# Query projections in units of 128 weight columns instead of one head of 96 at a time

## The chip, the cores and the metric

One Trainium2 chip, and the kernel runs on one of its cores. Five engines work from their own instruction streams and wait for each other by semaphores: PE (TensorE, matmuls; PEld is its weight load), ACT (ScalarE), DVE (VectorE), POOL (GpSimd) and SP (SyncE, which here only issues transfers). The metric is the time of one execution on the device in microseconds (us). All values are fp32; matmul operands are kept as a rounded part ("hi") and the remainder ("lo"), and each product is three matmuls.

## The reference

A block of two residual parts on x of 2 x 256 rows by 512. Cut to what matters:

```python
# attention: 16 query heads of 96, 4 key heads, keys = context (512) and x itself (256)
h = layernorm(x)
q = (h @ Wq.T)                                  # (2, 256, 16 * 96)
k, v = hidden @ Wk.T, hidden @ Wv.T             # hidden = concat(context, h), 4 * 96 each
attn = softmax(q @ k.T / sqrt(96))              # four query heads share one key head
x = x + tanh(g_xattn) * (attn @ v) @ Wo.T
# FFN of width 1792, weights = 4-bit codes through a 16-entry table, times a scale per 64
g, u = layernorm(x) @ Wg.T, layernorm(x) @ Wu.T
x = x + tanh(g_ffn) * (silu(g) * u) @ Wd.T
```

## The kernel before

**Stages.** All 512 rows are handled together, transposed (features on partitions). First the context's and x's keys and values are made in 25 units. Then the attention loop runs, then an FFN loop of 14 steps, each with one chunk of 128 hidden features.

**The attention loop** has 64 tiles (16 heads by 4 blocks of 128 rows), 16 tiles to a group of four heads that share a key head. A loop index `it` (a "step" from here on) runs over the tiles, and every engine walks the same steps with its own lag. PE in step `it` does the scores of tile `it` (L446 to L448), the transposes of the probabilities of tile `it` - 3 (L457), at odd steps the product with the values for two tiles (L471), and then what the list `MISC` puts there: query projections and Wo products. ACT evicts the transposed probabilities (`probT_hi`, L600) and the attention output (`oT_hi`, L605), makes the exponentials (`prob`, L613), casts weights to `hi` (`wq_hi` L560, `wo_hi` L564), does one dequantization step of the FFN weights (`code_in`, L553), and evicts a query (`qT_hi`, L538), in this order. DVE makes the row sum's reciprocal, the row maximum (`negmax`, L733), `probT_lo` (L741), `oT_lo`, and then `qT_lo` (L700), for which it waits until ACT has made `qT_hi`. POOL normalizes `prob` (L809), makes `wq_lo` (L793) and `wo_lo`, and ends a dequantized chunk with a product by its scales (L788).

**Queries.** A head's projection is four times three matmuls with 96 columns of weights and 512 rows moving, into bank 7 of PSUM. It is made at the step that `Q_AT` names; its weights are loaded and split at the steps in `WQ_AT`. The tile `qT` holds one group's four heads.

**Dequantization.** Each of the 14 chunks takes eight steps on ACT (`STEPS`), a pass over 128 x 1536 each. `dequant_places` deals the 112 passes out: 13 to the 25 units, one to each attention step except those in `heavy`, four to each FFN step until none is left. `heavy` is every second entry of the query list:

```python
heavy = [it for it, kind, _, _ in misc_items() if kind == "q"][::2]
places += [(("att", it), int(it not in heavy)) for it in range(TILES)]
```

After a chunk's last pass POOL multiplies (L788), and SP stores the chunk, loads the next codes, waits for the store and loads the next scales.

**SP's order.** SP issues one transfer after the other and stands still where one has to wait. In a step it takes the Wq load (`WQ_LOAD`), then the Wo load (`WO_LOAD`, at steps 5, 23, 39, 55), then the transfers of a chunk that ends in that step. ACT casts a Wo block at the steps 9, 10 and 11 of each group of 16.

**FFN loop.** In step m PE makes gate and up (24 matmuls) for chunk m and the down product (12) for chunk m - 1; ACT casts the next chunk's weights, applies silu, does its dequantization passes and asks for the weights of chunk m + 3; POOL makes `wf_lo` (L803) and then a chunk's product, if one ends in m.

Of the kernel before, what the change touches and what calls it, by code (L numbers as in the profile page):

```python
# [5 lines left out]
P = 128  # L6
ROWS, D = 512, 512
# [52 lines left out]
def misc_items():  # L60

    items = [(Q_AT[h], "q", h, 0) for h in range(H)]
    items += [(GT * g + at, "wo", g, r) for g in range(KV - 1) for r, at in enumerate((13, 17, 21, 23))]
    last = GT * (KV - 1)
    items += [(last + at, kind, r, 0) for kind, r, at in (
        ("rw", 0, 13), ("rw", 1, 15), ("x2", 0, 16), ("x2", 1, 17), ("rw", 2, 20), ("rw", 3, 20), ("x2", 2, 20),
        ("x2", 3, 20))]
    return sorted(items, key=lambda item: item[0])  # L70
# [8 lines left out]
TLAG, PLAG = 3, 4  # L79
ITERS = TILES + PLAG  # L80

Q_AT = [-1, -1, 2, 4] + [GT * g + at for g in range(1, KV) for at in (-5, -1, 2, 3)]
WQ_AT = [-1, -1, 0, 1] + [GT * g + at for g in range(1, KV) for at in (-8, -4, -2, 0)]
WQ_SPLIT = {WQ_AT[h]: h for h in range(2, H)}
WQ_LOAD = {WQ_AT[h - 2]: h for h in range(4, H)}
WO_LOAD = {5: 0, **{GT * g + 7: g for g in range(1, KV)}}
WO_SPLIT = {GT * g + 9 + c: (g, c) for g in range(KV) for c in range(OC)}

# [17 lines left out]
def flamingo_block(nc, x, ctx_t, wkv_t, wq_t, wo_t, codes, absmax, g_xattn, g_ffn, weights, out):  # L106
# [9 lines left out]
    with ExitStack() as ctx:  # L116
# [20 lines left out]
        rstd = sb(fixed, "rstd", [P, RT], F32)  # L137
        gates = sb(fixed, "gates", [P, 2], F32)
        gate_tanh = sb(fixed, "gate_tanh", [P, 2], F32)
        negmax = sb(fixed, "negmax", [P, 4], F32)  # L140
        rowsum = sb(fixed, "rowsum", [P, TILES], F32)
        rinv = sb(fixed, "rinv", [P, TILES], F32)
        wq_raw = sb(fixed, "wq_raw", [P, 2, DC, HD], F32)
        wq = [sb(fixed, f"wq_{s}", [P, 2, DC, HD], F32R) for s in ("hi", "lo")]
# [12 lines left out]
        wkv = [sb(early, f"wkv_{s}", [P, DC, 2 * KV * HD], F32R) for s in ("hi", "lo")]  # L157
        early.close()

        qT = [sb(att, f"qT_{s}", [HD, G, ROWS], F32R) for s in ("hi", "lo")]  # L160
        prob = sb(att, "prob", [P, 3, KEYS], F32)
        probT = [sb(att, f"probT_{s}", [P, 2, KT, 2 * P], F32R) for s in ("hi", "lo")]
        oT = [sb(att, f"oT_{s}", [P, OC, ROWS], F32R) for s in ("hi", "lo")]
# [2 lines left out]
        raw.close()  # L166
        wo_lo_part = sb(att, "wo_lo", [P, OC, D], F32R)
        wo = [sb(att, "wo_hi", [P, OC, D], F32R), wo_lo_part]
        xhat2 = sb(att, "xhat2", [P, 2, D], F32)
        att.close()  # L170
        att_kv.close()

# [190 lines left out]
        def _(pe):  # L363
# [6 lines left out]
            def both(pair, *idx):  # L370
                return [t[idx] for t in pair]
# [12 lines left out]
            def misc(n):  # L384
                _, kind, i, part = MISC[n]
                if n:
                    pe.wait_ge(misc_free, n)
                else:
                    pe.wait_ge(unit_lo, UNITS.index(X_T[-1]) + 1)
                o = bank[:, 7, :]  # L390
                if kind == "q":
                    pe.wait_ge(wq_lo, i + 1)
                    for c in range(DC):
                        mm = three(bank[0:HD, 7, :], both(wq, ALL, i % 2, c, ALL), both(xT, ALL, c, ALL),
                                   c == 0, c == DC - 1)
                elif kind == "x2":
                    pe.wait_ge(xhat_done, RT + i + 1)
                    for c in range(DC):
                        mm = pe.transpose(bank[:, 7, bass.ts(c, P)], xhat2[:, i % 2, bass.ts(c, P)], ident[:, :])
                else:  # L400
                    g, r = (i, part) if kind == "wo" else (KV - 1, i)
                    if r == 0:
                        pe.wait_ge(wo_lo, OC * (g + 1))
                    done = pieces_before((GT * g + GT // B * (r // 2 + 1)) // 2)
                    for c in range(OC):
                        pe.wait_ge(o_lo, done - (OC - 1 - c))
                        mm = three(o, both(oT, ALL, c, bass.ts(r, P)), both(wo, ALL, c, ALL), c == 0, c == OC - 1)
                mm.then_inc(misc_done, 1)
# [27 lines left out]
            def scores(t):  # L436
                h, r = tile_at(t)
                b, kv = r // 2, h // G
                if r == 0:
                    pe.wait_ge(misc_free, NM["q", h, 0] + 1)  # L440
                if t < 2:
                    pe.wait_ge(unit_lo, NU - 1 + t)
                if t >= 2:
                    pe.wait_ge(exp_done, t - 1)
                s = 2 * (t % 2)
                for o, keys in ((bank[:, s, :], slice(0, 512)), (bank[:, s + 1, 0:KEYS - 512], slice(512, KEYS))):  # L446
                    mm = three(o, both(qT, ALL, h % G, bass.ts(r, P)), both(kT, ALL, kv, b, keys), True, True)
                mm.then_inc(scores_done, 1)  # L448

            def transposes(t):  # L450
# [73 lines left out]
        def _(act):  # L524
# [7 lines left out]
            def misc(n):  # L532
                _, kind, i, part = MISC[n]
                if kind in ("wo", "rw"):
                    return
                act.wait_ge(misc_done, n + 1)
                if kind == "q":
                    act.mul(qT[0][:, i % G, :], bank[0:HD, 7, :], SCALE).then_inc(misc_hi, 1)  # L538
                else:
                    (hi, _), src = row_place(i)  # L540
                    act.copy(hi, src).then_inc(misc_hi, 1)
# [103 lines left out]
        def _(dve):  # L645
# [39 lines left out]
            def misc(n):  # L685
# [11 lines left out]
                    return  # L697
                dve.wait_ge(misc_hi, Q_HI[n] + 1)
                if kind == "q":
                    dve.scalar_tensor_tensor(out=qT[1][:, i % G, :], in0=bank[0:HD, 7, :], scalar=SCALE,  # L700
                                             in1=f32(qT[0][:, i % G, :]), op0=ALU.mult,
                                             op1=ALU.subtract).then_inc(misc_free, 1)
                else:
                    (hi, lo), src = row_place(i)
                    dve.tensor_tensor(lo, src, f32(hi), ALU.subtract).then_inc(misc_free, 1)
# [169 lines left out]
```

## Time and profile before

| | |
|---|---|
| median of 3 runs | 491.22 us (491.1 to 493.0) |
| the profiled execution | 491.32 us |
| its span, first to last instruction | 489.4 us |
| PE busy | 446.1 us, 91% |
| PE weight loads | 380.0 us, 78% |
| ACT busy | 365.7 us, 75% |
| DVE busy | 266.8 us, 55% |
| POOL busy | 227.4 us, 46% |
| mean granted clock of PE | 0.979 of 2.4 GHz |

The attention loop's first scores start at 74.25 us and the FFN's first full gate product at 370.08. A row of the timeline has the start in us from the span's start, the duration in us, the engine, the line, the instruction with what it writes and reads, its size, and in brackets the idle time of its engine just before it with what ended that idle time. Matmuls overlap each other, so the distance of two starts tells their cost, and not the duration of one.

### The profile page before, as it was taken

The page shows a single profiled execution, that of the slowest core. Times are in us where ns is not written, and L with a number is a line of the kernel's source. Part 1 is how long each engine was busy: PE and PEld are TensorE (multiplying, and loading weights), DVE is VectorE, ACT ScalarE, POOL GpSimd, SP SyncE. Part 2 cuts the span into 40 slices and gives each one's busy share as a digit, 9 for nine tenths or more (in the row PEclk, how much of TensorE's full clock was granted, in tenths as well). Part 3 has the DMA queues.
Part 4 walks back from the last instruction along what each step waited for, and adds up shares of the span by engine and source line. Part 5 has one row for each costly group of instructions (what it writes and reads, how often), then busy time and mean ns, then how long its engine had stood idle before and what let it go on. Part 6 is the DMA issues. An engine that isn't in the chain of part 4 may idle for free.

```text
span 489.4 us, 6687 instructions
## 1 busy us (share of the span) xinstructions
PE 446.1 (91%) x2492; PEld 380.0 (78%) x2492; DVE 266.8 (55%) x481; ACT 365.7 (75%) x545; POOL 227.4 (46%) x131
## 2 busy tenths in 40 slices
PE   4996998988999979999989999979768999999897
PEld 4975886877887868888878888867657888888675
DVE  4545534666665665566666556667754534542523
ACT  5419978899986888877898968897529999999200
POOL 0001023656842656643485544392418565865530
PEclk9997997999999998999999999999999999999989
DMA  7881061250530260160170060160315989783302
GB/s 225 280 169 36 1 193 32 100 175 1 172 71 1 77 199 1 52 191 0 45 232 16 2 194 0 66 190 5 129 31 181 230 269 264 243 195 136 129 2 86
DMA packets 14320, 56.53 MB, mean 116 GB/s; under 512 B 2000, under 2 KB 4048, under 8 KB 14288
## 3 DMA queue, kind: packets, MB, share of 16 engines
q1 hardware_dynamic: 12272, 45.10, 30.4%
q10 hardware_dynamic: 2016, 11.01, 7.3%
q8 instruction: 20, 0.33, 0.3%
q14 instruction: 12, 0.10, 0.1%
HBM read 44.04 MB, written 12.06 MB: 115 GB/s over the span
## 4 chain that ended last, share of the span: by engine, by line
PE 62%; ACT 13%; DMA 8%; DVE 6%; issue 4%; POOL 3%; SPq 2%; ACTq 0%; DVEq 0%; POOLq 0%
PE bank L366 19%; PE bank L368 18%; PE bank L367 18%; PE bank L457 7%; ACT code_in L553 5%; DMA wq_raw<-in_wq_t 4%; ACT prob L613 3%; DMA ffn_weights<-scale_in 2%; ACT probT_hi L600 1%; POOL scale_in L788 1%; POOL wf_lo L803 1%; DMA wo_raw<-in_wo_t 1%; DVE probT_lo L741 1%; SPq L314 1%; DMA ctx_raw<-in_ctx_t 1%
## 5 line engine op out<-in xcount | busy, mean ns | idle before, releaser
L553 ACT ACTIVATE code_in<-code_in 128x1536 f32<-128x1536 f32 (+1 forms) x112 | 166.0, 1486 | 1.0
L809 POOL TENSOR_TENSOR prob<-prob,rinv 128x768 f32<-128x768 f32 x64 | 93.7, 1467 | 72.2 <-DVE rinv L727 72.0
L741 DVE TENSOR_TENSOR probT_lo<-bank,probT_hi 128x384 fp32r<-128x384 f32 x128 | 65.0, 549 | 34.3 <-ACT probT_hi L600 34.3
L457 PE MATMUL bank<-ident,prob 128*128 128x128 f32 x384 | 55.9, 281 | 16.5 <-DVE probT_lo L741 15.6
L600 ACT CAST probT_hi<-bank 128x384 fp32r<-128x384 f32 x128 | 54.8, 483 | 20.2 <-PE bank L457 20.2
L803 POOL TENSOR_TENSOR wf_lo<-wf_raw,wf_hi 128x1536 fp32r<-128x1536 f32 x14 | 49.6, 3541 | 41.7 <-ACT wf_hi L578 41.7
L788 POOL TENSOR_TENSOR scale_in<-code_in,scale_in 128x1536 f32<-128x1536 f32 x14 | 50.1, 3579 | 34.4 <-ACT code_in L553 34.4
L733 DVE TENSOR_REDUCE negmax<-bank 128x1 f32<-128x768 f32 x64 | 60.9, 951 | 3.1 <-PE bank L368 2.7
L613 ACT ACTIVATE prob<-bank,negmax 128x768 f32<-128x768 f32 x64 | 58.0, 906 | 4.3 <-DVE negmax L733 3.9
L457 PEld LDWEIGHTS bank<-ident,prob 128*128 128x128 f32 x384 | 42.3, 141 | 23.5 <-issue 17.5
L366 PE MATMUL bank<-probT_hi,v 128*96 128x256 f32 x192 | 56.6, 295 | 1.1 <-DVE probT_lo L741 1.1
L368 PE MATMUL bank<-probT_hi,v 128*96 128x256 f32 x192 | 54.0, 281 | 0.0
L367 PE MATMUL bank<-probT_lo,v 128*96 128x256 f32 x192 | 53.7, 280 | 0.0
L366 PE MATMUL bank<-xT_hi,wf_hi 128*128 128x512 f32 (+1 forms) x120 | 46.5, 387 | 5.3 <-POOL wf_lo L803 3.8
L366 PE MATMUL bank<-kT_hi,qT_hi 96*128 96x512 f32 (+1 forms) x128 | 46.7, 364 | 1.9 <-DVE kT_lo L714 1.4
L756 DVE TENSOR_TENSOR hid<-bank,sg 128x512 f32<-128x512 f32 x14 | 9.7, 692 | 68.2 <-PE bank L368 57.9
L368 PE MATMUL bank<-xT_hi,wf_lo 128*128 128x512 f32 (+1 forms) x120 | 46.3, 385 | 0.0
L367 PE MATMUL bank<-xT_lo,wf_hi 128*128 128x512 f32 (+1 forms) x120 | 46.1, 384 | 0.0
L367 PE MATMUL bank<-kT_lo,qT_hi 96*128 96x512 f32 (+1 forms) x128 | 44.1, 344 | 0.0
L368 PE MATMUL bank<-kT_hi,qT_lo 96*128 96x512 f32 (+1 forms) x128 | 43.7, 342 | 0.0
L793 POOL TENSOR_TENSOR wq_lo<-wq_raw,wq_hi 128x384 fp32r<-128x384 f32 x16 | 16.2, 1013 | 37.8 <-ACT wq_hi L560 37.7
L366 PEld LDWEIGHTS bank<-probT_hi,v 128*96 128x96 f32 x192 | 31.5, 164 | 1.3 <-issue 1.3
(99 smaller groups left out, 930.4 us busy)
## 6 DMA issues: line engine op xcount, KB each, us to landing
code_in<-in_codes SPq DMA_DIRECT2D x14, 768.0 KB, 5.6
scale_in<-in_absmax SPq DMA_DIRECT2D x28, 384.0 KB, 5.7
ffn_weights<-scale_in SPq DMA_DIRECT2D x14, 768.0 KB, 4.0
wf_raw<-ffn_weights ACTq DMA_DIRECT2D x14, 768.0 KB, 4.9
wq_raw<-in_wq_t SPq DMA_DIRECT2D x16, 192.0 KB, 2.4
wo_raw<-in_wo_t SPq DMA_DIRECT2D x4, 768.0 KB, 5.4
ctx_raw<-in_ctx_t SPq DMA_DIRECT2D x8, 256.0 KB, 4.9
wkv_raw<-in_wkv_t SPq DMA_DIRECT2D x4, 384.0 KB, 4.2
```

What stands on the lines that cost most here:

```text
L366: pe.matmul(o, a[0], b[0], start=first, stop=False)
L367: pe.matmul(o, a[0], b[1], start=False, stop=False)
L368: return pe.matmul(o, a[1], b[0], start=False, stop=last)
L457: mm = pe.transpose(bank[:, 4 + k, bass.ts(j, P)], prob[:, t % 3, bass.ts(3 * k + j, P)], ident[:, :])
L553: act.activation(src.bitcast(F32), src if j == 0 else src.bitcast(F32), ACT.Prelu, bias=bias, scale=scale, alpha=alpha).then_inc(bent, 1)
L600: act.copy(hi, src).then_inc(pt_hi, 1)
L613: act.activation(prob[:, it % 3, :], bank[:, s:s + 2, :].rearrange("p a n -> p (a n)")[:, 0:KEYS], ACT.Exp, bias=negmax[:, it % 4:it % 4 + 1],
L733: dve.tensor_reduce(negmax[:, it % 4:it % 4 + 1], bank[:, s:s + 2, :].rearrange("p a n -> p (a n)")[:, 0:KEYS], AX.X, ALU.max, negate=True ...
L741: dve.tensor_tensor(lo, src, f32(hi), ALU.subtract).then_inc(pt_lo, 1)
L788: pool.tensor_tensor(scale_in[:, i % 2, :], code_in[:, i % HELD, :].bitcast(F32), scale_in[:, i % 2, :], ALU.mult).then_inc(w_ready, 1)
L803: pool.tensor_tensor(wf[1][:, m % 3, :], wf_raw[:, m % 2, :], f32(wf[0][:, m % 3, :]), ALU.subtract).then_inc(wf_lo, 1)
L809: pool.tensor_tensor(prob[:, (it - 1) % 3, :], prob[:, (it - 1) % 3, :], rinv[:, it - 1:it].to_broadcast([P, KEYS]), ALU.mult).then_inc(no ...
```

## The change

Queries are projected in units of 128 weight columns. Unit j of a group's three (`OC` = 3) holds the 96 columns of head j and 32 columns of the group's fourth head, in the way in which the keys are already stored; the host lays Wq out so. There are 12 units (`QU`) instead of 16 projections, so `Q_AT`, `WQ_AT`, `WQ_SPLIT` and `WQ_LOAD` have three entries to a group. A unit leaves PSUM in two pieces, rows 0 to 95 into the head's place in `qT` and rows 96 to 127 into a third of the fourth head's place, by ACT and then DVE as before. The fourth head's place alternates between two slots (`query_slot`), and `qT` has five instead of four. Some small tiles move to another region of SBUF, and `xhat2` shares the memory of `wq_raw`. Since `heavy` is made from the query list, it changes too: steps 2, 15, 27, 34 and 47 instead of 2, 11, 18, 27, 34, 43 and 50, which moves the dequantization passes.

```diff
-    items = [(Q_AT[h], "q", h, 0) for h in range(H)]
+    items = [(Q_AT[u], "q", u, 0) for u in range(QU)]
...
-Q_AT = [-1, -1, 2, 4] + [GT * g + at for g in range(1, KV) for at in (-5, -1, 2, 3)]
-WQ_AT = [-1, -1, 0, 1] + [GT * g + at for g in range(1, KV) for at in (-8, -4, -2, 0)]
+Q_AT = [-1, -1, 2] + [GT * g + at for g in range(1, KV) for at in (-5, -1, 2)]
+WQ_AT = [-1, -1, 0] + [GT * g + at for g in range(1, KV) for at in (-8, -4, -1)]
...
-        qT = [sb(att, f"qT_{s}", [HD, G, ROWS], F32R) for s in ("hi", "lo")]
+        qT = [sb(att, f"qT_{s}", [HD, G + 1, ROWS], F32R) for s in ("hi", "lo")]
...
+        def query_slot(h):
+            return h % G if h % G < OC else OC + h // G % 2
+
+        def query_pieces(u):
+            g, j = divmod(u, OC)
+            pieces = ((slice(0, HD), slice(0, HD), j), (slice(HD, P), bass.ts(j, P - HD), query_slot(G * g + OC)))
+            return [(qT[0][at, s, :], qT[1][at, s, :], bank[rows, 7, :]) for rows, at, s in pieces]
...
-                        mm = three(bank[0:HD, 7, :], both(wq, ALL, i % 2, c, ALL), both(xT, ALL, c, ALL),
+                        mm = three(o, both(wq, ALL, i % 2, c, ALL), both(xT, ALL, c, ALL),
                                    c == 0, c == DC - 1)
...
-                    pe.wait_ge(misc_free, NM["q", h, 0] + 1)
+                    pe.wait_ge(misc_free, NM["q", kv * OC + min(h % G, OC - 1), 0] + 1)
...
-                    act.mul(qT[0][:, i % G, :], bank[0:HD, 7, :], SCALE).then_inc(misc_hi, 1)
+                    for hi, _, src in query_pieces(i):
+                        ins = act.mul(hi, src, SCALE)
+                    ins.then_inc(misc_hi, 1)
...
-                    dve.scalar_tensor_tensor(out=qT[1][:, i % G, :], in0=bank[0:HD, 7, :], scalar=SCALE,
-                                             in1=f32(qT[0][:, i % G, :]), op0=ALU.mult,
-                                             op1=ALU.subtract).then_inc(misc_free, 1)
+                    for hi, lo, src in query_pieces(i):
+                        ins = dve.scalar_tensor_tensor(out=lo, in0=src, scalar=SCALE, in1=f32(hi), op0=ALU.mult,
+                                                       op1=ALU.subtract)
+                    ins.then_inc(misc_free, 1)
```

Three places show what moves. On ACT in step 11, before (`wo_hi` is the cast of the third Wo block, `code_in` a dequantization pass):

```order
L605 CAST oT_hi<-bank 32x256 x3
L613 ACTIVATE prob,rowsum<-bank,negmax 128x768
L564 CAST wo_hi<-wo_raw 128x512
L538 ACTIVATE qT_hi<-bank 96x512
L600 CAST probT_hi<-bank 128x3x128 x2
```

and now:

```order
L619 CAST oT_hi<-bank 32x256 x3
L627 ACTIVATE prob,rowsum<-bank,negmax 128x768
L578 CAST wo_hi<-wo_raw 128x512
L567 ACTIVATE code_in<-code_in 128x1536
L551 ACTIVATE qT_hi<-bank 96x512
L551 ACTIVATE qT_hi<-bank 32x512
L614 CAST probT_hi<-bank 128x3x128 x2
```

A dequantization pass stands ahead of the query's eviction, and the eviction is two instructions. On SP around the third Wo load (`wo_raw`, step 39), before (`ffn_weights` is the store of a chunk, `code_in` and `scale_in` the loads behind it):

```order
L303 DMA wq_raw<-in_wq_t 128x384
L351 DMA wo_raw<-in_wo_t 128x1536
L320 DMA ffn_weights<-scale_in 128x1536
L308 DMA code_in<-in_codes 128x1536
L314 DMA scale_in<-in_absmax 64x1536 x2
L303 DMA wq_raw<-in_wq_t 128x384 x2
```

and now:

```order
L315 DMA wq_raw<-in_wq_t 128x512
L332 DMA ffn_weights<-scale_in 128x1536
L320 DMA code_in<-in_codes 128x1536
L326 DMA scale_in<-in_absmax 64x1536 x2
L363 DMA wo_raw<-in_wo_t 128x1536
L315 DMA wq_raw<-in_wq_t 128x512
```

The Wo load has moved from ahead of a chunk's store to behind it, since that chunk ends in step 38 instead of 39. On POOL at the end of the attention loop, from step 63 on, before (`rough` belongs to the second layer norm, `prob` is the last tile's normalization, `wf_lo` the first FFN chunk):

```order
L780 TENSOR_TENSOR rough<-vareps,neghalf 128x1
L809 TENSOR_TENSOR prob<-prob,rinv 128x768
L803 TENSOR_TENSOR wf_lo<-wf_raw,wf_hi 128x1536
L780 TENSOR_TENSOR rough<-vareps,neghalf 128x1 x2
L803 TENSOR_TENSOR wf_lo<-wf_raw,wf_hi 128x1536
L788 TENSOR_TENSOR scale_in<-code_in,scale_in 128x1536
```

and now:

```order
L795 TENSOR_TENSOR rough<-vareps,neghalf 128x1
L803 TENSOR_TENSOR scale_in<-code_in,scale_in 128x1536
L824 TENSOR_TENSOR prob<-prob,rinv 128x768
L818 TENSOR_TENSOR wf_lo<-wf_raw,wf_hi 128x1536
L795 TENSOR_TENSOR rough<-vareps,neghalf 128x1 x2
L818 TENSOR_TENSOR wf_lo<-wf_raw,wf_hi 128x1536 x2
```

The product of a chunk has moved from the first FFN step to step 63, ahead of the last tile's normalization.

## Rows read from the trace of the kernel before

**Rows 1.** The page's busy time, share of the span and instructions of each engine

```profile
PE 446.1 (91%) x2492; PEld 380.0 (78%) x2492; DVE 266.8 (55%) x481; ACT 365.7 (75%) x545; POOL 227.4 (46%) x131
```

**Rows 2.** Groups by line and shape: xcount | busy us, mean ns | idle before

```profile
L600 ACT CAST probT_hi<-bank 128x384 fp32r<-128x384 f32 x128 | 54.8, 483 | 20.2 <-PE bank L457 20.2
...
L700 DVE SCALAR_TENSOR_TENSOR qT_lo<-bank,qT_hi 96x512 fp32r<-96x512 f32 x16 | 11.0, 687 | 33.2 <-ACT qT_hi L538 33.2
...
L538 ACT ACTIVATE qT_hi<-bank 96x512 fp32r<-96x512 f32 x16 | 9.4, 590 | 8.5 <-PE bank L368 8.4
...
L714 DVE TENSOR_TENSOR kT_lo<-bank,kT_hi 32x512 fp32r<-32x512 f32 x9 | 6.2, 694 | 0.1
...
L587 ACT CAST kT_hi<-bank 32x512 fp32r<-32x512 f32 x9 | 5.2, 579 | 0.1
```

**Rows 3.** Timeline, query projection of step 11 and the two steps behind it

```profile
118.51 0.40 PE L366 MATMUL bank<-xT_hi,wq_hi 128*96 128x512 f32 x1
...
119.21 0.40 PE L366 MATMUL bank<-kT_hi,qT_hi 96*128 96x512 f32 x1
...
120.04 0.69 DVE L700 SCALAR_TENSOR_TENSOR qT_lo<-bank,qT_hi 96x512 fp32r<-96x512 f32 x1 [1.28 <-ACT qT_hi L538]
...
122.26 0.92 PE L457 MATMUL bank<-ident,prob 128*128 128x128 f32 x6
```

**Rows 4.** Timeline, transposes of step 17, behind the projection of step 15

```profile
138.69 0.93 PE L457 MATMUL bank<-ident,prob 128*128 128x128 f32 x6
```

**Rows 5.** Timeline, query of step 19 and the transposes of step 21

```profile
155.57 0.58 ACT L538 ACTIVATE qT_hi<-bank 96x512 fp32r<-96x512 f32 x1
...
157.71 1.01 DVE L741 TENSOR_TENSOR probT_lo<-bank,probT_hi 128x384 fp32r<-128x384 f32 x2
...
158.40 0.92 PE L457 MATMUL bank<-ident,prob 128*128 128x128 f32 x6 [0.75 <-DVE probT_lo L741]
```

**Rows 6.** Timeline, the chunk of step 21 and the second Wo

```profile
164.21 3.49 POOL L788 TENSOR_TENSOR scale_in<-code_in,scale_in 128x1536 f32<-128x1536 f32 x1 [3.66 <-ACT code_in L553]
...
179.60 0.62 ACT L564 CAST wo_hi<-wo_raw 128x512 fp32r<-128x512 f32 x1 [1.39 <-DMA wo_raw<-in_wo_t]
...
182.70 1.43 PE L457 MATMUL bank<-ident,prob 128*128 128x128 f32 x6 [3.02 <-DVE probT_lo L741]
```

**Rows 7.** Timeline, the pass of step 38, the third Wo, transposes of step 43

```profile
237.22 1.50 ACT L553 ACTIVATE code_in<-code_in 128x1536 f32<-128x1536 f32 x1
...
248.81 0.61 ACT L564 CAST wo_hi<-wo_raw 128x512 fp32r<-128x512 f32 x1
...
251.90 0.92 PE L457 MATMUL bank<-ident,prob 128*128 128x128 f32 x6 [1.52 <-DVE probT_lo L741]
```

**Rows 8.** Timeline, the last tile's normalization and its transposes

```profile
344.42 1.47 POOL L809 TENSOR_TENSOR prob<-prob,rinv 128x768 f32<-128x768 f32 x1
...
348.09 0.92 PE L457 MATMUL bank<-ident,prob 128*128 128x128 f32 x6
```

**Rows 9.** Timeline, FFN: passes of step 1, POOL behind them, PE's steps 3 and 12

```profile
375.92 6.04 ACT L553 ACTIVATE code_in<-code_in 128x1536 f32<-128x1536 f32 x4
...
383.40 3.53 POOL L803 TENSOR_TENSOR wf_lo<-wf_raw,wf_hi 128x1536 fp32r<-128x1536 f32 x1 [4.29 <-ACT wf_hi L578]
386.89 3.71 POOL L788 TENSOR_TENSOR scale_in<-code_in,scale_in 128x1536 f32<-128x1536 f32 x1
...
387.62 0.40 PE L366 MATMUL bank<-xT_hi,wf_hi 128*128 128x512 f32 x1
...
464.99 0.50 PE L366 MATMUL bank<-xT_hi,wf_hi 128*128 128x512 f32 x1 [2.27 <-POOL wf_lo L803]
```

**Rows 10.** Stretches of 3.4 us: busy us of each engine, granted clock (PEclk), DMA

```profile
182.80:186.20 3.40, 3.40 (x17) 3.40 (x18) 1.92 (x5) 3.08 (x6) 2.56 (x3) 0.50 0.00 0
...
466.10:469.50 3.40, 3.40 (x10) 2.61 (x9) 0.00 (x0) 0.00 (x0) 3.17 (x1) 0.50 0.00 0
```

**Rows 11.** Timeline, the first two Wq casts

```profile
37.41 0.97 ACT L560 CAST wq_hi<-wq_raw 128x384 fp32r<-128x384 f32 x2 [10.87 <-DMA wq_raw<-in_wq_t]
```

More of the change, by code:

```diff
@@ L20 @@
 OC = G * HD // P
+QU = KV * OC
 F32 = mybir.dt.float32
@@ L80 @@
 ITERS = TILES + PLAG
-Q_AT = [-1, -1, 2, 4] + [GT * g + at for g in range(1, KV) for at in (-5, -1, 2, 3)]
-WQ_AT = [-1, -1, 0, 1] + [GT * g + at for g in range(1, KV) for at in (-8, -4, -2, 0)]
-WQ_SPLIT = {WQ_AT[h]: h for h in range(2, H)}
-WQ_LOAD = {WQ_AT[h - 2]: h for h in range(4, H)}
+Q_AT = [-1, -1, 2] + [GT * g + at for g in range(1, KV) for at in (-5, -1, 2)]
+WQ_AT = [-1, -1, 0] + [GT * g + at for g in range(1, KV) for at in (-8, -4, -1)]
+WQ_SPLIT = {WQ_AT[u]: u for u in range(2, QU)}
+WQ_LOAD = {WQ_AT[u - 2]: u for u in range(4, QU)}
 WO_LOAD = {5: 0, **{GT * g + 7: g for g in range(1, KV)}}
@@ L139, in flamingo_block @@
         gate_tanh = sb(fixed, "gate_tanh", [P, 2], F32)
[L140 to L144, printed above, removed]
+        wq_raw = sb(fixed, "wq_raw", [P, 2, DC, P], F32)
+        wq = [sb(fixed, f"wq_{s}", [P, 2, DC, P], F32R) for s in ("hi", "lo")]
         code_in = sb(fixed, "code_in", [P, HELD, FW], I32)
@@ L158, in flamingo_block @@
         early.close()
-        qT = [sb(att, f"qT_{s}", [HD, G, ROWS], F32R) for s in ("hi", "lo")]
+        qT = [sb(att, f"qT_{s}", [HD, G + 1, ROWS], F32R) for s in ("hi", "lo")]
+        negmax = sb(att, "negmax", [P, 4], F32)
+        rowsum = sb(att, "rowsum", [P, TILES], F32)
+        rinv = sb(att, "rinv", [P, TILES], F32)
         prob = sb(att, "prob", [P, 3, KEYS], F32)
@@ L168, in flamingo_block @@
         wo = [sb(att, "wo_hi", [P, OC, D], F32R), wo_lo_part]
-        xhat2 = sb(att, "xhat2", [P, 2, D], F32)
+        xhat2 = wq_raw.rearrange("p i c n -> p i (c n)")
         att.close()
@@ L446, in scores @@
                 for o, keys in ((bank[:, s, :], slice(0, 512)), (bank[:, s + 1, 0:KEYS - 512], slice(512, KEYS))):
-                    mm = three(o, both(qT, ALL, h % G, bass.ts(r, P)), both(kT, ALL, kv, b, keys), True, True)
+                    mm = three(o, both(qT, ALL, query_slot(h), bass.ts(r, P)), both(kT, ALL, kv, b, keys), True, True)
                 mm.then_inc(scores_done, 1)
@@ L854 @@
         "wkv_t": np.concatenate([spread(a["L0_xattn_Wk"].reshape(KV, HD, D)).reshape(KV * HD, D).T, a["L0_xattn_Wv"].T], axis=1).reshape(DC, P, 2 * KV * HD),
-        "wq_t": a["L0_xattn_Wq"].T.reshape(DC, P, H, HD).transpose(2, 1, 0, 3).reshape(H, P, DC * HD),
+        "wq_t": spread(a["L0_xattn_Wq"].reshape(KV, G, HD, D)).reshape(QU, P, DC, P).transpose(0, 3, 2, 1).reshape(QU, P, DC * P),
         "wo_t": spread(a["L0_xattn_Wo"].T.reshape(KV, G, HD, D)).transpose(0, 2, 1, 3).reshape(KV, P, OC * D),
```

## The prediction

> **What bounds the kernel now.** I read the page's busy shares first. PE is busy for 91% of the span, its weight loads for 78%, ACT for 75% [rows 1]. So the projections that the change saves look as if they would come back whole. An average over stages can't decide that, so I then followed the 64 steps of the attention loop in the timeline, engine by engine, and looked at each step for who is late. The loop has two kinds of stretch. Where a step holds neither a query projection nor a Wo product, ACT is late (a dequantization step, called a bend below, of 1.5 us sits in nearly every one) and PE waits for probT_lo: 1.52 us ahead of the transposes at 251.90 [rows 7]. Where a step holds one, PE runs through without idle time, but only just: the transposes at 122.26 and 138.69 follow a projection by one step, carry no idle time, and need probT_lo, which stands on DVE behind qT_lo, which waits for ACT's qT_hi [rows 3, 4]. The eviction chain of a query and PE are level there. That is the place where the change adds work.
>
> **Projections removed.** Three matmuls of a projection start 0.70 us apart from the next work (118.51 to 119.21) [rows 3], so twelve take 2.8 us; a column of 128 instead of 96 weights adds none, as the moving side stays at 512 columns. The four units fewer stand at steps 4, 19, 35 and 51: 11.2 us of PE time. What comes back is less, since another chain ends next. At step 19 ACT goes from its bend at 155.57 to qT_hi; without it, probT_hi starts there, its first half takes 0.48 [rows 2], probT_lo then starts at about 156.08 instead of 157.71 and the transposes at 156.75 instead of 158.40 [rows 5]. So ACT's bend is next, and the gain is **1.65 us at each of steps 19, 35, 51**. At step 4 the neighbours are bound by ACT, and step 2's query is evicted in two pieces (below), which takes most back: I take 0.45, between 0 and 1.9. Together −5.4.
>
> **Evictions in two pieces.** A unit leaves the bank as 96 rows and as 32 rows, ACT then DVE, and DVE starts when ACT has done both. A 32-row piece costs what a 96-row piece does: 579 ns on ACT and 694 on DVE in the key projections, against 590 and 687 for the queries [rows 2]. So the chain grows by 0.6 + 0.7 = 1.3 us. The Trainium skill (ScalarE: Activation LUTs, Rules for kernel authors) counts an activation by elements along the free side, about 0.3 us plus 0.83 ns each; that would be an estimated 0.72 us for the piece, the same idea and a little more. At steps 15, 27, 31 and 47 nothing covers it, since PE has no idle time one step on [rows 4]; step 31 also gets the Wq cast of step 30, +0.25. **+5.45**. At step 18, 34 and 50 it lies beside ACT's idle time and costs nothing. Bounds: 0 if hidden, 5.45 if not; I take the upper, which rows 4 speak for.
>
> **Bends moved.** The steps without a bend are every second query's. With three per group they become 2, 15, 27, 34, 47; steps 11, 18, 43 and 50 gain a bend, 15 and 47 lose one. At 15 and 47 ACT had slack, so nothing is gained; at 18 and 50 ACT is idle. At steps 11 and 43 ACT is the late one: the bend of 1.5 us (6.04 for four [rows 9]), less overlap, puts qT_hi 1.3 later, and the second pieces 1.3 more. DVE already waited 1.28 for qT_hi there [rows 3]. **+2.6 twice, +5.2.**
>
> **Stores, and the weights queued behind them.** Two bends earlier means that each dequantized chunk ends earlier: in steps 11, 20, 29, 38, 46, 55, 63 instead of 12, 21, 30, 39, 48, 57 and the first FFN step. Behind a chunk's end SP waits for POOL's product, stores, waits for the store, loads scales. A Wo load written behind that waits with it. Today that hits the second Wo: POOL's product starts at 164.21, and the Wo cast can't start before 179.60, 15.4 us later; ACT waits 1.39 and PE 3.02 us [rows 6]. PE's usual gap there is 1.52 [rows 7], and the clock then fell to 1.2 GHz for 3.4 us [rows 10], in which PE was busy throughout and did half. With the chunk ending at step 20 this goes: −1.5 −1.5 = −3.0. But the third Wo, today loaded ahead of the chunk of its step 39, now stands behind the chunk of step 38. The bend of step 38 ends at 238.72; 0.14 + 15.4 later is 254.25; ACT is ready for the cast at 248.81 [rows 7]. **ACT waits 5.4 us**, PE with it, nearly 7 us in all, and the clock should fall again: 1.7 if for 3.4 us of PE-bound work, of which step 43's bend hides some; I take 0.75. +6.15 −3.0 = **+3.15**.
>
> **The end of attention and the FFN.** The product of step 63's chunk (3.5 us) stands on POOL ahead of the normalization at 344.42, which then ends at 349.4 instead of 345.89; the transposes at 348.09 [rows 8] move by **+1.25**, and nothing covers it, since the FFN waits for these rows. In the FFN the last chunk is stored before its weights are asked for: PE's wait of 2.27 us at 464.99 [rows 9] and the slow 3.4 us behind it [rows 10] go, −4.0. Instead a chunk now ends with the fourth bend of an odd step. In FFN step 1 that is 381.96; product 3.7, then wf_lo 3.5, to 389.2, where PE wants it at 387.62 [rows 9]: +1.6. At four later odd steps 12 matmuls (2.8), the gate's activation (0.6), four bends (6.0), the product and wf_lo come to 16.7 us in a row, against 16.8 for two steps of 36 matmuls each; with the small gaps between them I add 0.3 at each, between 0 and 0.5. **−1.2** in all.
>
> **The start.** Two Wq transfers are a third larger and the last in a queue that ACT waits 10.87 us for, and two casts of 512 instead of 384 follow [rows 11]: +0.35, between 0 and 0.6.
>
> **The sum.** −5.4 + 5.45 + 5.2 + 3.15 + 1.25 − 1.2 + 0.35 = +8.8. It is made on the profiled execution, 491.32 us (span 489.4 and 1.9 around it), 0.1 above the median of 491.22: **500.0 us**, 1.8% slower.
>
> **Rivals.**
> PE is the bound and the rest rides beside it. Then four projections give back 11.2 and, at steps 21, 37 and 53, the gaps of 0.75 [rows 5], and neither pieces nor bends cost anything: 8.0 + 8.1 + 2.6 better than forecast, **481**. Its place is the step behind each projection; it decides if ACT and DVE end a query at least 1.3 us before PE's next transposes. For it speaks the 91%; against it the rows without idle time, where the chain ends level with PE [rows 3, 4]. The Trainium skill (Trainium Kernel Development and Optimization, Best Practices) asks for tiles of 128 partitions always, which is this rival's rule. It also calls matmul busy time a bad measure and takes weight loads (Perfetto Trace Analysis, Identifying the Most-Contended Engine); by that PE at 78% and ACT at 75% [rows 1] are level, which is why this rival gets a tenth and no more.
> The third Wo is not late (its transfer runs faster without neighbours, or the steps between are longer): 6.15 less, **493.9**. Against it: the same chain took 15.4 us at step 21, and 10.1 us lie between 238.72 and 248.81 [rows 6, 7].
> The two pieces are hidden at all six exposed steps: 8.05 less, **492**. Rows 3 and 4 speak against it.
> The clock falls behind the new waits of 2.6 us at steps 13 and 45 too, as it did behind 2.27 [rows 9, 10], 1.7 each: **503.5**. For it: that row; against: 1.52 left it high.
>
> **How the numbers follow.** Forecast 0.55, PE-bound 0.10, Wo in time 0.15, pieces hidden 0.10, clock 0.10. The range leaves out the PE-bound case, half of the hidden pieces and half of the clock: 491.5 to 503.5. A measurement here tells about 0.5% from no change, 488.8 to 493.7. Faster: the PE-bound case and a little of the hidden pieces, 0.12. Same: most of the hidden pieces and nearly half of the Wo case, 0.15. Slower: 0.73.
>
> **What would show it.** ACT idle some 5 us ahead of the third Wo cast, PE idle near 7 us at step 43 with a low clock behind it, and no wait ahead of the second. Idle time of about 1.3 us ahead of the transposes at steps 17, 33 and 49, and 2.6 at step 13. The transposes of step 21 only 1.65 us closer to step 18 than now. No wait of PE near the FFN's end, one of 1.6 us in its third step. If PE's idle time in attention shrinks instead, the PE-bound rival holds; if the third Wo lands before ACT asks, that one.

## The result, and the profile after

| | before | after |
|---|---|---|
| median of 4 runs each | 491.16 us (490.94 to 493.0) | 514.91 us (510.39 to 516.19) |
| ratio, 95% interval | | 1.0459 (1.0390 to 1.0527) |
| profiled execution, span | 491.32, 489.4 | 510.39, 508.6 |
| mean granted clock | 0.979 | 0.959 |

The change costs 4.6%, where 1.8% were forecast. The profiled execution of after is the fastest of its four; what is read below explains its 19.1 us, and not the further 4.5 to the median. Ratios leave out executions over 1.5% above the fastest of their kernel, while medians count all; two of the traces below, of the third Wo ahead and of two more steps without a bend, are of such executions.

The page of after, busy time of each engine and granted clock in 40 slices, beside [rows 1]:

```profile
PE 442.1 (87%) x2444; PEld 381.9 (75%) x2444; DVE 268.8 (53%) x489; ACT 369.9 (73%) x549; POOL 225.4 (44%) x127
...
PEclk9997998899989999999978998999888999999999
```

PE is busy 4.0 us less, for 48 matmuls fewer, in a longer span: what was added is idle time and low clock. The steps tell where. A stretch goes from the first score of its first step to the first score of the step behind its last; PE's idle time in it stands in brackets:

| stretch | before | after | change | forecast |
|---|---|---|---|---|
| start to the first score | 74.25 | 73.06 | -1.2 | +0.35 |
| steps 2 to 5 | 16.46 (0) | 16.21 (1.42) | -0.25 | -0.45 |
| 11 to 14 | 18.09 (1.53) | 20.83 (4.37) | +2.74 | +2.6 |
| 15 to 17 | 14.81 (0) | 17.98 (1.69) | +3.17 | +1.3 |
| 19 to 21, 35 to 37 | 30.41 (1.50) | 27.19 (3.27) | -3.22 | -3.3 |
| 51 to 53 | 15.20 (0.75) | 15.18 (1.64) | 0 | -1.65 |
| 27 to 30 | 21.10 (3.02) | 19.56 (3.12) | -1.54 | -1.7 |
| 31 to 33 | 14.81 (0) | 16.68 (1.93) | +1.87 | +1.55 |
| 43 to 46 | 18.08 (1.52) | 29.17 (9.82) | +11.09 | +8.75 |
| 47 to 49 | 14.85 (0) | 16.44 (1.69) | +1.59 | +1.3 |
| step 63 to the FFN's first matmul | 24.33 | 29.28 | +4.95 | +1.25 |
| FFN, to PE's last matmul | 127.39 | 127.07 | -0.3 | -1.2 |

The steps not listed, and the end behind PE's last matmul, sum to +0.3. Four places of after follow, from the timeline. First the query of step 15, where [rows 4] had no idle time:

```profile
137.22 1.20 ACT L551 ACTIVATE qT_hi<-bank 96x512 fp32r<-96x512 f32 x2 [1.04 <-PE bank L380]
...
138.46 1.39 DVE L715 SCALAR_TENSOR_TENSOR qT_lo<-bank,qT_hi 96x512 fp32r<-96x512 f32 x2 [3.22 <-ACT qT_hi L551]
...
139.88 0.16 DVE L742 RECIPROCAL rinv<-rowsum 128x1 f32<-128x1 f32 x1
...
140.13 1.47 POOL L824 TENSOR_TENSOR prob<-prob,rinv 128x768 f32<-128x768 f32 x1 [2.57 <-DVE rinv L742]
...
141.65 0.92 PE L469 MATMUL bank<-ident,prob 128*128 128x128 f32 x6 [1.69 <-POOL prob L824]
```

The two pieces take 1.20 on ACT and 1.39 on DVE, as forecast (the merged rows show only the larger shape). The reciprocal stands behind them on DVE, POOL's normalization behind the reciprocal, PE behind that. In before this chain was already level with PE: the normalization ends at 138.78, and PE's transposes start at 138.69 [rows 4], as near as POOL's rough spans tell:

```profile
137.31 1.47 POOL L809 TENSOR_TENSOR prob<-prob,rinv 128x768 f32<-128x768 f32 x1 [3.86 <-DVE rinv L727]
```

Then the third Wo, which answers to [rows 7]:

```profile
240.56 3.52 POOL L803 TENSOR_TENSOR scale_in<-code_in,scale_in 128x1536 f32<-128x1536 f32 x1 [2.28 <-ACT code_in L567]
...
244.11 0.33 SPq L332 DMA_DIRECT2D ffn_weights<-scale_in  x1
...
248.19 1.11 SPq L326 DMA_DIRECT2D scale_in<-in_absmax  x2
249.35 0.58 SPq L363 DMA_DIRECT2D wo_raw<-in_wo_t  x1
...
256.11 0.62 ACT L578 CAST wo_hi<-wo_raw 128x512 fp32r<-128x512 f32 x1 [5.46 <-DMA wo_raw<-in_wo_t]
...
259.21 1.51 PE L469 MATMUL bank<-ident,prob 128*128 128x128 f32 x6 [7.10 <-DVE probT_lo L756]
```

SP issues the Wo load 8.8 us after the product began, behind the store and the scales. Product to cast takes 15.55, ACT waits 5.46, PE 7.10: all three as forecast (15.4, 5.4, nearly 7). The end of attention, beside [rows 8]:

```profile
358.63 3.49 POOL L803 TENSOR_TENSOR scale_in<-code_in,scale_in 128x1536 f32<-128x1536 f32 x1
...
358.95 3.19 DVE L684 TENSOR_TENSOR newton<-rough 128x1 f32<-128x1 f32 x1
...
362.06 1.48 POOL L824 TENSOR_TENSOR prob<-prob,rinv 128x768 f32<-128x768 f32 x1
...
362.17 1.39 DVE L685 SCALAR_TENSOR_TENSOR newton<-newton,vareps 128x1 f32<-128x1 f32 x1
...
364.99 1.11 PE L411 MATMUL bank<-ident,wq_raw 128*128 128x128 f32 x4 [3.25 <-DVE xT_lo L720]
```

An operation on 128 x 1 numbers lasts 3.19 us and ends when POOL's product ends; the next lasts 1.39 and ends with POOL's normalization. They make the row norm (`newton`, `rstd`) for which PE's transposes wait (of `xhat2`, which shares the memory of `wq_raw`). From step 63 to the FFN PE is idle for 7.81 us instead of 5.34, and its clock is at half for 6.8 us, where before had full clock: of the +4.95 about half is idle time and half is work at the low clock. Last that clock, by windows (length, PE busy with its matmuls counted, granted clock, DMA share and GB/s):

```profile
142.80:146.20 3.40, 3.40 (x18) 0.50 0.00 0
255.40:262.30 6.90, 3.09 (x15) 0.51 0.07 25
272.50:275.90 3.40, 3.40 (x18) 0.50 0.00 0
310.00:313.50 3.50, 3.50 (x19) 0.51 0.02 5
364.70:371.50 6.80, 5.83 (x26) 0.50 0.92 258
```

The second begins within the wait of 7.10 (step 43), the others at the end of or behind those of 1.69 (step 17), 2.72 (45), 1.11 (53) and 3.25 (the end of attention). Before had one such window in the loop behind its first six steps, at 182.8 [rows 10]. In those six both kernels had the low clock too, before from 77.0 to 83.8, after from 77.9 to 81.3 and from 88.2 to 91.6.

### The profile page after: what moved, and what is told of

It is laid out like the page before. It is cut to its first block, busy times and chain, and to the rows that moved or that the text cites. A ratio compares the mean times of both kernels' runs of the same rounds, so it can differ in the third digit from the quotient of the medians.

```text
span 508.6 us, 6587 instructions
## 1 busy us (share of the span) xinstructions
PE 442.1 (87%) x2444; PEld 381.9 (75%) x2444; DVE 268.8 (53%) x489; ACT 369.9 (73%) x549; POOL 225.4 (44%) x127
## 4 chain that ended last, share of the span: by engine, by line
PE 57%; ACT 17%; DVE 8%; DMA 7%; issue 5%; POOL 4%; SPq 2%; ACTq 0%; DVEq 0%; POOLq 0%
PE bank L378 17%; PE bank L380 17%; PE bank L379 17%; ACT code_in L567 6%; PE bank L469 6%; DMA wq_raw<-in_wq_t 3%; ACT prob L627 3%; ACT probT_hi L614 2%; POOL prob L824 2%; ACT qT_hi L551 2%; POOL scale_in L803 1%; DMA wo_raw<-in_wo_t 1%; ACT oT_hi L619 1%; DVE probT_lo L756 1%; DVE qT_lo L715 1%
## 5 line engine op out<-in xcount | busy, mean ns | idle before, releaser
L469 PE MATMUL bank<-ident,prob 128*128 128x128 f32 x384 | 57.8, 287 | 33.4 <-DVE probT_lo L756 23.4
L469 PEld LDWEIGHTS bank<-ident,prob 128*128 128x128 f32 x384 | 43.9, 145 | 40.1 <-issue 19.5
L614 ACT CAST probT_hi<-bank 128x384 fp32r<-128x384 f32 x128 | 55.0, 484 | 13.6 <-PE bank L469 13.4
L378 PE MATMUL bank<-probT_hi,v 128*96 128x256 f32 x192 | 59.7, 311 | 0.7 <-DVE probT_lo L756 0.7
L379 PE MATMUL bank<-probT_lo,v 128*96 128x256 f32 x192 | 56.8, 296 | 0.0
L380 PE MATMUL bank<-probT_hi,v 128*96 128x256 f32 x192 | 56.3, 293 | 0.0
L378 PEld LDWEIGHTS bank<-probT_hi,v 128*96 128x96 f32 x192 | 33.8, 176 | 1.0 <-issue 1.0
L619 ACT CAST oT_hi<-bank 96x256 fp32r<-96x256 f32 (+1 forms) x48 | 17.6, 366 | 23.2 <-PE bank L380 22.7
```

Source lines behind the costliest of these rows:

```text
L378: pe.matmul(o, a[0], b[0], start=first, stop=False)
L379: pe.matmul(o, a[0], b[1], start=False, stop=False)
L380: return pe.matmul(o, a[1], b[0], start=False, stop=last)
L469: mm = pe.transpose(bank[:, 4 + k, bass.ts(j, P)], prob[:, t % 3, bass.ts(3 * k + j, P)], ident[:, :])
L614: act.copy(hi, src).then_inc(pt_hi, 1)
```

## The experiments

**Each half alone.** The first kernel is after with the old places of the bends; the second is before with the new ones.

```diff
-    heavy = [it for it, kind, _, _ in misc_items() if kind == "q"][::2]
+    heavy = [2, 11, 18, 27, 34, 43, 50]      # units alone, in after
+    heavy = [2, 15, 27, 34, 47]              # bends alone, in before
```

> The changed kernel with the bends at the places of the kernel before (no bend in steps 2, 11, 18, 27, 34, 43, 50): the query units alone. My theory (the change costs time through the query's eviction chain, the moved bends with the Wo load behind them, and POOL's product in step 63, each followed by low clock): projections -5.4, second pieces 1.3 at each of steps 11, 15, 27, 31, 43 and 47 (+7.8), cast +0.25, start +0.35, so +3 over the kernel before: 494, up to 498 with low clock behind some of the waits. The second Wo is waited for as before, the third is not, and the end of attention stands as before. Rival (PE is the bound and the moved bends alone cost): 480 to 485.

> The kernel before with the bends of the changed kernel (none in steps 2, 15, 27, 34, 47), its queries still heads of 96 rows: the moved bends alone. My theory: +1.3 at each of steps 11 and 43, second Wo -3.0, third Wo late by 5.4 to 7 with low clock behind it, the end of attention +5 as in the changed kernel, FFN -0.4 to -1.2: 8 to 12 over the kernel before, 499 to 503. Rival (the units are a gain and the bends cost it all): 512 or more. Rival (the units cost it all): 491.

Units alone 502.58, ratio 1.0228 (1.0149 to 1.0307); bends alone 501.65, 1.0239 (1.0183 to 1.0295). The excesses, 2.28 and 2.39 per cent, sum to 4.67, and after's is 4.59: within their intervals they add up. The PE-bound rival is refuted, since the units by themselves are a loss. They cost more than I expected (13 against 3 to 7): PE's idle time at steps 17, 33 and 49 is 1.93 to 1.95 where 1.3 was expected, low clock follows two of them, and the wait for the second Wo is 4.21 instead of before's 3.02. Timeline of the units alone, step 17, and its clock by windows:

```profile
142.41 0.92 PE L469 MATMUL bank<-ident,prob 128*128 128x128 f32 x6 [1.93 <-POOL prob L824]
```

```profile
143.30:146.80 3.50, 3.50 (x19) 0.51 0.00 0
```

With the bends alone step 11 costs 1.29 (1.3 expected), the second Wo gives back 3.02 (3.0), the stretch from step 43 costs 8.94 and the end of attention 7.4, with the clock at half for 10.2 and 13.7 us there. Timeline of both:

```profile
248.98 0.62 ACT L564 CAST wo_hi<-wo_raw 128x512 fp32r<-128x512 f32 x1 [5.35 <-DMA wo_raw<-in_wo_t]
...
252.08 1.51 PE L457 MATMUL bank<-ident,prob 128*128 128x128 f32 x6 [7.00 <-DVE probT_lo L741]
...
348.13 3.48 POOL L788 TENSOR_TENSOR scale_in<-code_in,scale_in 128x1536 f32<-128x1536 f32 x1
...
348.45 3.18 DVE L670 TENSOR_TENSOR newton<-rough 128x1 f32<-128x1 f32 x1
```

**The third Wo ahead of its chunk.**

```diff
-WO_LOAD = {5: 0, **{GT * g + 7: g for g in range(1, KV)}}
+WO_LOAD = {5: 0, 23: 1, 38: 2, 55: 3}
```

> The changed kernel with the third Wo load written at step 38 ahead of that step's chunk on SP's queue, instead of step 39 behind it. My theory (the load stands behind the chunk's product and store, and ACT waits for it): the wait of 5 us ahead of the third Wo cast goes, PE's idle time at step 43 falls from 7.1 to between 1.5 and 2.8, and the low clock at 255 to 262 goes: 6 to 8 below the changed kernel, 504 to 508. Rival (the eviction chain of step 43's query is as late by itself): within 2 of the changed kernel.

510.52, 1.0331 (1.0223 to 1.0439), 1.3 points better than after, though the intervals overlap, and not the 504 to 508 expected. Steps 43 to 46, all at full clock here, fall from 29.17 to 20.80, by 8.4, so the late Wo with the clock behind it is worth that and not 6.15. In its timeline the load goes first and PE's wait is 1.53:

```profile
250.80 0.33 SPq L363 DMA_DIRECT2D wo_raw<-in_wo_t  x1
251.24 0.37 SPq L332 DMA_DIRECT2D ffn_weights<-scale_in  x1
...
260.75 0.92 PE L469 MATMUL bank<-ident,prob 128*128 128x128 f32 x6 [1.53 <-DVE probT_lo L756]
```

**The product of step 63, moved twice.** First behind POOL's normalization, then behind `wf_lo` of the FFN's first chunk:

```diff
-                multiply(("att", it))
+                if it != TILES - 1:
+                    multiply(("att", it))
+                if it == TILES:                 # first run; in the second at TILES + 2, behind split_wf(0)
+                    multiply(("att", TILES - 1))
```

> The changed kernel with POOL's product of the chunk that ends in step 63 issued one step later, behind the normalization of the last tile. My theory (the product holds back both POOL's normalization and the small VectorE operations of the row normalization): the VectorE operation of 3.19 us is at 0.2 to 1.2 again and the end of attention shortens by 3.3 to 5: 507 to 511. Rival (the product only delays POOL's normalization, as the prediction has it): 1.25 shorter, 513 to 514. Rival (the product was covered): no change.

> The changed kernel with POOL's product of the chunk that ends in step 63 issued three and a half steps later, behind wf_lo of the first FFN chunk, where VectorE's row normalizations are past or still ahead. My theory (a VectorE operation that reads only SBUF stands still while POOL's product runs; the run before this one, in which the product came right behind POOL's normalization, moved the wait from one small operation to the next and gained nothing): no small VectorE operation at the end of attention lasts over 1.2 us, and the stretch from step 63 to the first FFN matmul is 3.3 to 5 shorter than the changed kernel's 29.3, that is 24.3 to 26: 507 to 511 with the start and the clock as in the changed kernel. Rival (the end of attention is late for another reason, such as bends or stores): the stretch stays at 29.

The first gained nothing: 512.61, 1.0447 (1.0374 to 1.0519), the stretch 29.40. Its timeline shows why:

```profile
362.69 1.17 DVE L684 TENSOR_TENSOR newton<-rough 128x1 f32<-128x1 f32 x1
...
363.80 3.46 POOL L803 TENSOR_TENSOR scale_in<-code_in,scale_in 128x1536 f32<-128x1536 f32 x1
363.89 3.38 DVE L685 SCALAR_TENSOR_TENSOR newton<-newton,vareps 128x1 f32<-128x1 f32 x1
```

The wait has moved to the next DVE operation that meets the product. In the second run the stretch is 24.05, before's 24.33 and 5.2 below after's; 507.59, 1.0279 (1.0197 to 1.0362):

```profile
361.31 1.17 DVE L684 TENSOR_TENSOR newton<-rough 128x1 f32<-128x1 f32 x1
362.51 0.16 DVE L685 SCALAR_TENSOR_TENSOR newton<-newton,vareps 128x1 f32<-128x1 f32 x1
362.70 0.16 DVE L687 SCALAR_TENSOR_TENSOR rstd<-newton,rough 128x1 f32<-128x1 f32 x1
...
371.02 3.50 POOL L803 TENSOR_TENSOR scale_in<-code_in,scale_in 128x1536 f32<-128x1536 f32 x1
```

So the 5 us at the end of attention come from DVE being held while POOL's product runs, and not from POOL's queue: PE's idle time falls from 7.81 to 5.02, and the low clock behind it, worth the other 2.4, is gone too. The Trainium skill (SBUF — State Buffer, section SBUF: two separate sides) has the rule: a DVE operation with two inputs in SBUF and a GpSimd operation that reads SBUF exclude each other for a whole instruction. The rows agree: 3.19, 3.18 and 3.38 beside a product, 0.16 alone; `probT_lo`, which reads PSUM and one SBUF tile, keeps its 0.55 inside a product.

**The 32-row pieces one step later.**

```diff
-                    for hi, _, src in query_pieces(i):
+                    for hi, _, src in query_pieces(i)[:1 if i >= 2 else 2]:
 ...             # step it, behind the exponential (and alike on DVE, which then frees the bank):
+                for _, kind, u, _ in [m for m in MISC if m[0] == it - 1 and m[1] == "q" and m[2] >= 2]:
+                    hi, _, src = query_pieces(u)[1]
+                    act.mul(hi, src, SCALE).then_inc(piece_hi, 1)
```

> The changed kernel with each unit's 32-row piece (ACT and DVE) one step later, behind that step's probability evictions; the bank is free again before its next use. My theory (the second pieces stand in the chain at the transposes one step on): the idle time of 1.7 to 1.95 at steps 17, 33 and 49 goes to 0 to 0.4, at steps 13, 29 and 45 it falls by 0.6 to 1.3, and low clock behind these goes where it was: 7 to 11 below the changed kernel, 504 to 508. Rival (ACT's work per stretch decides, not the chain): the same idle time comes one step later, and the time stays within 3 of the changed kernel.

513.17, 1.0390 (1.0305 to 1.0475): the theory held where it spoke, and the time did not fall. Idle time is 0 at step 17, 0.37 at 33, 0 at 49, and 1.5 to 1.7 less at 11 to 14, 27 to 30 and 43 to 46. But PE now waits at steps 20, 36 and 52, with low clock behind it: 3.58 in steps 19 to 21 instead of 1.64, which last 16.83 instead of 13.59:

```profile
160.03 0.59 ACT L632 ACTIVATE qT_hi<-bank 32x512 fp32r<-32x512 f32 x1
...
160.65 0.70 DVE L769 SCALAR_TENSOR_TENSOR qT_lo<-bank,qT_hi 32x512 fp32r<-32x512 f32 x1 [1.08 <-ACT qT_hi L632]
...
161.41 0.80 PE L378 MATMUL bank<-kT_hi,qT_hi 96*128 96x512 f32 x1 [3.58 <-DVE qT_lo L769]
```

The third head's scores start two steps behind its projection and wait for the unit's release, so there both pieces have to be early.

**Idle time of PE filled**, in after and then, with more places, in the kernel with the third Wo ahead:

```diff
+FILL = {13: 19, 17: 11, 29: 10, 33: 13, 43: 50, 45: 18, 49: 11}
+FILL = {13: 19, 17: 11, 21: 7, 29: 10, 33: 13, 37: 7, 43: 10, 45: 19, 49: 11, 53: 7}    # second run
 ...
+                for _ in range(FILL.get(it, 0)):
+                    pe.matmul(bank[0:HD, 6, 2 * P:4 * P], v[:, 0, 0, 0:HD], v[:, 0, 1:3, 0:P], start=True, stop=True)
```

> The changed kernel with matmuls of no use in TensorE's idle time at steps 13, 17, 29, 33, 43, 45 and 49 (10 to 50 matmuls of 256 columns at each, 0.13 us each by the values' rows, ended 0.2 to 0.5 before the wait does), into a part of a bank that nobody reads. My theory (low clock follows idle time of TensorE, and costs about 1.5 for each 3.4 us): no low clock from step 13 to step 53, against five windows of 3.4 us there in the changed kernel (two of them in one piece), and these steps are 6 to 8 shorter. Rival (the low clock comes at its own times, not from the idle time): as many windows as before, the same time or a little over.

> The changed kernel with the third Wo load ahead of the chunk of step 38, as in an earlier run, and with matmuls of no use in TensorE's idle time at steps 13, 17, 21, 29, 33, 37, 43, 45, 49 and 53, so that no idle time of over 0.6 is left there. In the first run with such matmuls six of seven filled idle times had no low clock behind them, but it stayed behind the three of 1.1 and more that were left. My theory (low clock follows idle time of TensorE of over about 1): no low clock from step 13 to step 54, against three windows there in the kernel with this Wo load and nothing filled, so 4.5 to 6 less in these steps. Rival (low clock comes at its own times): two windows or more there, and no gain.

The first: 512.35, 1.0366 (1.0278 to 1.0455), no certain gain. None of the six idle times that were filled to 0.6 or less had low clock behind it (in after those of steps 17 and 45 had). It stayed at step 43, where Wo came later still than the matmuls lasted, and came behind the 1.1 us of steps 37 and 53. Timeline of step 43:

```profile
254.66 6.00 PE L502 MATMUL bank<-v 128*96 128x256 f32 x50
260.38 0.62 ACT L583 CAST wo_hi<-wo_raw 128x512 fp32r<-128x512 f32 x1 [7.02 <-DMA wo_raw<-in_wo_t]
...
263.49 0.87 PE L470 MATMUL bank<-ident,prob 128*128 128x128 f32 x3 [2.83 <-DVE probT_lo L761]
```

In the second, 501.53, 1.0201 (1.0155 to 1.0247), there is no low clock in 192 us; steps 13 to 53 are 5.7 shorter than in the trace without the matmuls, and the loop 4.2, as the clock fell at step 61, where nothing was filled. The ratio's interval overlaps with that of the run without them. Windows over steps 13 to 53, with the matmuls and then without:

```profile
117.00:309.00 192.00, 184.75 (x1225) 1.00 0.26 79
```

```profile
122.00:317.00 195.00, 174.46 (x1094) 0.96 0.26 78
```

That the fall follows the idle time, and does not come at its own times, is shown by counting places in all traces. Idle time of 2.5 to 2.8 at steps 13 and 45, of 1.7 to 1.95 at 17, 33 and 49 and of 1.1 at 21, 37 and 53 had a fall in 20 of 45 cases where nothing was filled, and in none of 16 where it was.

**A version that gains.** All remedies in one; then the third unit's pieces both early again; then two more steps without a bend; then filled idle time. The base and the step to the second:

```diff
+    heavy = [2, 11, 12, 27, 28, 43, 44]
+WO_LOAD = {5: 0, 21: 1, 39: 2, 55: 3}
 # second: LATER = [u for u in range(OC, QU) if u % OC < 2] in place of i >= 2
 # third: heavy = [2, 11, 12, 19, 27, 28, 35, 43, 44]
 # fourth: second, with FILL = {7: 5, 9: 6, 11: 9, 21: 7, 27: 9, 37: 7, 43: 9, 53: 7, 59: 9, 61: 10}
```

> All remedies in one: query units, the 32-row pieces one step later, no bend in steps 2, 11, 12, 27, 28, 43, 44 (so that the chunks end in steps 13, 21, 31, 39, 49, 57 and the first FFN step, none in 63), second Wo load ahead of the chunk of step 21 and third ahead of that of step 39. My theory: against the kernel before, projections -1.6 at each of steps 19, 35 and 51 (-4.8), second Wo wait -3.0, idle at steps 13, 29, 45 by up to -1.5 each from the bend taken out of the step ahead, end of attention and FFN as before, low clock in at most two windows: 480 to 485 where the kernel before has 490. Rival (the eviction chain still decides at steps 17, 33, 49): 488 to 492.

> As the run with all remedies, but only the first two units of a group evict their 32-row piece a step later; the third, whose query the step after next asks for, evicts both at once as in the changed kernel. In that run TensorE stood 3.58 idle ahead of the scores of steps 20, 36 and 52, since these scores wait for the release of the third unit's bank, and 2.98 at steps 2 to 6. My theory: steps 19 to 22, 35 to 38 and 51 to 54 come back to 13.6 each (from 17.9, 18.4 and 16.9) and steps 2 to 6 to 16.2 (from 19.1): 15 less than that run's 495.5 to 497, so 480 to 484, 1.5 to 2 per cent faster than the kernel before. Rival (the low clock moves to other idle times and takes half of it): 487 to 490.

> As the run beside it, with two more steps without a bend, 19 and 35. There the bend stands between the exponential and the probability eviction that TensorE waits 1.1 for at steps 21 and 37. My theory: 1.1 to 1.6 less at each, with two low-clock windows less likely: 2 to 5 less than the run beside it, 476 to 481. Rival (the bends cost as much again in the FFN, which then holds 44 of them instead of 42, or the wait for the third unit stays): within 1.

> The fastest version so far (two of three small pieces later, seven steps without a bend, both Wo loads ahead of their chunks), with matmuls of no use in TensorE's idle time at steps 7, 9, 11, 21, 27, 37, 43, 53, 59 and 61 (5 to 10 of 256 columns each, ended 0.2 to 0.6 before the wait does). My theory (low clock follows idle time of over about 1, and filled idle time has none behind it): its two low-clock windows in the loop, behind steps 37 and 53, go; 2 to 4 less than the run without them, 484 to 486, 1.2 to 1.7 per cent faster than the kernel before. Rival (the matmuls of no use delay the evictions' consumers as much as the clock gives): within 1 of the run without them.

| | us | ratio to before | loop, steps 0 to 62, in its trace |
|---|---|---|---|
| before | 492.1 to 492.9 beside them | | 260.2 |
| all remedies | 497.23 | 1.0094 (1.0054 to 1.0133) | 268.5 |
| third unit early | 487.76 | 0.9916 (0.9878 to 0.9955) | 256.8 |
| two more steps | 492.27 | 1.0001 (0.9974 to 1.0028) | 253.7 |
| filled | 485.54 | 0.9876 (0.9828 to 0.9924) | 252.2 |

The first missed for the reason of the run with late pieces. The second gains 0.8%, about half of what was expected, since low clock came back behind steps 37 and 53. The third won 3.1 in the loop of its trace, and in all lost 0.85 points to the second, so more was lost outside the loop. The place that its trace shows is the FFN, which now held 44 bends: PE's wait for `wf_lo` near its end, 2.31 in the second version, was 5.12. That the two more bends did it was not tested. Timelines of the second and the third:

```profile
464.00 0.50 PE L379 MATMUL bank<-xT_hi,wf_hi 128*128 128x512 f32 x1 [2.31 <-POOL wf_lo L828]
```

```profile
471.56 0.79 PE L379 MATMUL bank<-xT_hi,wf_hi 128*128 128x512 f32 x1 [5.12 <-POOL wf_lo L828]
```

The fourth has the lowest median, 1.2% ahead of before, as expected; its interval overlaps with the second's. Its loop is 4.6 shorter than the second's: 3.1 at steps 35 to 37 and 51 to 53, where idle time was filled and the clock kept, and 1.4 in steps 2 to 5, where nothing was filled and the low clock of the second (79.6 to 86.5) did not come. Windows over 270 us, from the first steps of its loop to the start of the FFN, and the same of the second:

```profile
80.00:350.00 270.00, 255.22 (x1681) 1.00 0.28 88
```

```profile
84.00:354.00 270.00, 246.85 (x1588) 0.98 0.28 87
```

One rival was not run: before's heads of 96 with the same loads, bends and filling. How much of the 0.8 to 1.2% the units themselves bring stays open; the second Wo in time was worth 3.0 us with before's heads, in the run with the bends alone.

## Why the prediction fell short

- **Projections removed, -1.65 at each of steps 19, 35, 51: right.** -1.60 and -1.62; at 51 low clock took it back (the same stretch is 13.6 in runs without it). PE does wait in between: 0.53 ahead of the scores of step 21, for ACT's exponential, which the prediction had not seen.
- **Evictions in two pieces, +1.3 uncovered: the place was right, the size too small, the way partly wrong.** PE's idle time was 1.69 to 1.95. The prediction sent the delay through `probT_lo`; PE's last wait is for POOL's normalization, whose reciprocal stands behind both pieces on DVE. Without a fall of the clock the stretch grew by 1.6 (steps 47 to 49). With the 32-row pieces moved PE's idle time was 0 to 0.37.
- **Bends moved, +2.6 at steps 11 and 43: right** at 11 (+2.74; 1.29 with the bends alone, 1.47 with the units alone).
- **Second Wo -3.0: right** (3.02 with the bends alone). **Third Wo: mechanism and idle time right, the term mis-sized**: 6.15 forecast, 8.4 measured. Its clock part, 0.75, was the guess.
- **The clock: the failed step of the loop.** The forecast let it fall behind the third Wo only and gave falls at steps 13 and 45 a tenth. It fell at steps 17, 43, 45 and 53; +1.6 at 17, +1.6 at 53 and some 2 at 43 to 46 (the 2.3 by which the third Wo's term fell short) were not in the sum.
- **End of attention, +1.25: the failed step of the tail.** It counted POOL's queue alone. The product holds DVE as well, and the clock falls behind that wait; the two together cost 4.95, about half each. The trace of before had a row for the first, 1.17 for the same operation beside the normalization:

```profile
344.74 1.17 DVE L670 TENSOR_TENSOR newton<-rough 128x1 f32<-128x1 f32 x1
```

- **FFN -1.2: right in part**, -0.3 measured. The wait of 2.27 near its end went, and the 1.6 in its third step came as 1.38, at 409.89. A wait of 1.65 one step earlier, where before waits 0.48, and low clock from 385.1 to 388.5 were not in the sum.
- **Start +0.35: wrong**, -1.2, with the low clock there 2.4 earlier (37.0 instead of 39.4); what sets that stays open, as first scores started between 71.1 and 78.9 in these traces.

Together the loop missed by 7.3, the tail by 3.7, the FFN by 0.9 and the start by -1.5: 10.4 between the 8.8 forecast and the 19.2 of the profiled span.

## What to carry to other kernels

Where a chain of evictions ends level with the matmuls, work taken off TensorE buys only what that chain lets through: here 1.6 us where 2.8 of matmuls went, at three places. The 128-row units by themselves lose 2.3%, with the moved bends 4.6%, and a kernel that has them gains 0.8 to 1.2% once pieces, bends and loads are moved. Price a wait of TensorE with the low clock that may follow, here 1.5 to 1.6 us for a fall of 3.4 us, not with its idle time alone. Before moving a long POOL operation, look at the DVE operations with two SBUF inputs that it would meet.

## What had not been expected of the hardware

- A DVE operation on 128 x 1 numbers took 3.18 to 3.38 us beside POOL's product, 1.17 to 1.39 beside its normalization, 0.16 alone.
- The granted clock fell to half also behind short idle times, but not each time. Counted from step 6 to step 53 in the 14 traces: each of 34 falls came during an idle time of over 1.0 or up to 1.2 us behind its end. Of idle times over 2.1, 19 of 22 had a fall with them, of those from 1.25 to 2.1 it was 5 of 54 (all among the 15 of 1.7 to 1.95), of those from 0.6 to 1.25 it was 10 of 57. These ten are all of 1.1 us at steps 21, 37 and 53, where 0.53 of idle time came 2 us earlier; there it was 10 of 22. Why one of them is followed by a fall and another isn't was not found.
- TensorE's idle time could be given to matmuls of no use without a loss, and the clock was kept there: the steps with them were 5.7 us shorter in one pair of traces and 3.1 in another. The intervals of the two ratios overlap in each pair.
